# Routed expert layer: row gathers seven tiles ahead, turns four, last layer three behind, and token lists built one slab earlier with GpSimd one-hots

**Trace summary.** One profiled execution on the slowest core, in us unless ns is written; L12 is line 12 of the kernel. 1 busy time (PEld: TensorE's weight loads), 2 busy tenths in 40 slices (PEclk: granted clock), 3 DMA queues, 4 the chain that ended last, 5 costly groups with the idle time before them and its releaser, 6 DMA issues.

```text
span 1646.4 us, 22884 instructions; the slowest of 8 cores (1625.7 to 1646.4 us)
## 1 busy us (share of the span) xinstructions
PE 1504.6 (91%) x7667; PEld 692.0 (42%) x7667; DVE 716.7 (44%) x1291; ACT 362.3 (22%) x541; POOL 414.8 (25%) x378
## 2 busy tenths in 40 slices
PE   4999999868998999989958999996999997999994
PEld 2444444334443444434423444442444443444441
DVE  4998777443554556466721222221222222222221
ACT  4888233132231222211101111110111110111110
POOL 1000000000000000001012555543555543555542
PEclk9999999999999999999988999997999998999997
DMA  9999999897699777999665777799887899877785
GB/s 203 222 210 155 166 111 110 116 256 165 210 200 268 173 211 200 179 177 195 222 207 100 128 129 128 120 264 204 137 128 125 124 266 233 140 134 126 110 186 101
DMA packets 247426, 281.50 MB, mean 171 GB/s; under 512 B 180751, under 2 KB 181135, under 8 KB 244624
## 3 DMA queue, kind: packets, MB, share of 16 engines
q0 software_dynamic: 72352, 146.94, 52.1%
q1 hardware_dynamic: 170352, 124.70, 32.2%
q10 hardware_dynamic: 4608, 8.39, 1.5%
HBM read 612.03 MB, written 115.87 MB: 442 GB/s over the span
## 4 chain that ended last, share of the span: by engine, by line
PE 71%; DMA 13%; DVE 8%; issue 5%; ACT 1%; DVEq 0%; POOL 0%; SPq 0%; ACTq 0%; POOLq 0%
PE PH L673 13%; PE PC L673 13%; PE PA L493 7%; PE PY L689 6%; PE PY L614 5%; PE PC L493 5%; DMA xT<-xT 5%; PE PH L595 5%; PE PH L604 4%; PE ptb L689 3%; PE rt L689 3%; DMA out<-xo,ent_sb 3%; DMA x_cache<-xc 2%; DVE wbuf L765 2%; PE PA L563 2%
## 5 line engine op out<-in xcount | busy, mean ns | idle before, releaser
L406 POOL DMA_INDIRECT w<-we_cache,widx x172 | 172.6, 1004 | 328.8 <-PE PC L673 80.3
L673 PE MATMUL PH<-w,xT 128*128 128x512 bf16 x824 | 199.7, 386 | 50.5 <-DMA xT<-xT 50.3
L493 PE MATMUL PA<-w,xT 128*128 128x512 bf16 x1024 | 234.7, 382 | 3.6 <-DVE w L777 3.6
L1193 ACT ACTIVATE h1s<-PH 128x512 f32<-128x512 f32 x119 | 71.0, 596 | 756.1 <-PE PH L673 555.8
L1030 DVE TENSOR_TENSOR xT<-h1s,PH 128x512 bf16<-128x512 f32 x69 | 47.5, 688 | 364.2 <-PE PH L673 355.4
L673 PE MATMUL PC<-w,xT 128*128 128x512 bf16 x824 | 197.1, 382 | 0.0
L493 PEld LDWEIGHTS PA<-w,xT 128*128 128x128 bf16 x1024 | 98.1, 98 | 120.2 <-issue 9.3
L673 PEld LDWEIGHTS PH<-w,xT 128*128 128x128 bf16 x824 | 81.2, 99 | 151.8 <-issue 57.8
L689 PE MATMUL PY<-w,xT 128*128 128x512 bf16 x560 | 128.2, 382 | 6.4 <-DMA w<-we_cache,widx 6.4
L430 POOL DMA_INDIRECT out<-xo,ent_sb x69 | 110.4, 1601 | 82.5 <-DMA out<-xo,ent_sb 61.9
L673 PEld LDWEIGHTS PC<-w,xT 128*128 128x128 bf16 x824 | 81.4, 99 | 99.9 <-issue 4.8
(11 more groups left out here) (141 smaller groups left out, 1601.8 us busy)
## 6 DMA issues: line engine op xcount, KB each, us to landing
xc<-x SPq DMA_DIRECT2D x64, 512.0 KB, 9.4
x_cache<-xc SPq DMA_DIRECT2D x32, 512.0 KB, 10.6
xo<-x_cache SPq DMA_DIRECT2D x32, 512.0 KB, 7.9
out<-xo SPq DMA_DIRECT2D x32, 512.0 KB, 6.2
we_cache<-ew1t POOLq DMA_DIRECT2D x6, 2048.0 KB, 38.0
we_cache<-ew3t POOLq DMA_DIRECT2D x6, 2048.0 KB, 40.9
we_cache<-ew2t POOLq DMA_DIRECT2D x6, 2048.0 KB, 43.9
ln_cache<-xc ACTq DMA_DIRECT2D x32, 256.0 KB, 9.2
```

Of the source, the lines that this page charges most:

```text
L406: g.indirect_dma_start(out=wb[3 * a + m][:, :], out_offset=None, in_=we_hbm[m][:, :], in_offset=IOA(ap=widx[:, j:j+1], axis=0), bounds_che ...
L493: ins = t.matmul(dst[:, h*512:(h+1)*512], xT_v[:, c, i*128:(i+1)*128], wv[w][:, c, h*512:(h+1)*512], start=(c == 0), stop=(c == KC - 1))
L673: ins = t.matmul(banks[half], xgT[n % 4][:, c, :], wv[3 * a + m][:, c, half*512:(half+1)*512], start=(c == 0), stop=(c == KC - 1))
L1193: s.activation(out=h1s[u % 2][:], in_=H1[b], func=AF.Silu).then_inc(s_silu, 1)
```

**Timings so far.**

| What | Value |
|---|---|
| Time, median of 3 runs | 1653.34 us (1653.21 to 1694.12) |
| Profiled execution, its own time | 1648.02 us |
| Its span on the slowest core (all cores 1625.7 to 1646.4) | 1646.4 us |
| Busy: TensorE / VectorE / ScalarE / GpSimd | 1504.6 / 716.7 / 362.3 / 414.8 us |
| Shared expert's last slab ends, routed layer begins | about 847 us |

**Task.**

```python
# per sequence; LN = layernorm without scale or shift
h = LN(x); q, k, v = h @ Wq, h @ Wk, h @ Wv
gq = sum_s(q * softmax(q / 32)); p = gq * k
gk = sum_s(p * softmax(p / 32))
x = x + q + (gk * v) @ Wr

t = LN(x)
probs = sigmoid(t @ gate_w.T + gate_b)
w, idx = top_k(probs, 2); w = w / (sum(w) + 1e-8)
y = 0
for e in range(6):                       # 1024 -> 1024 -> 1024 each
    h = silu(t @ ew1[e].T) * (t @ ew3[e].T)
    y = y + weight_of(e) * (h @ ew2[e].T)
z = silu(t @ fc1.T) * (t @ fc2.T) @ fc3.T   # shared expert, all tokens
out = x + y + z
```

**Change tried.** The row gathers get eight buffers and are issued seven tiles ahead, the turns get six buffers and go four tiles ahead (the first four within the last slab's instructions of SyncE), and the last layer runs three tiles behind the hidden layer. GpSimd makes the one-hots with 128 single-column compares, before it issues the first weight loads; VectorE keeps the multiplication into `selB`. All eight list sums are in slab 6, and `list_entries` is in slab 7 at its first step.

```diff
-    PART_U = {(NSUB - 2, j): j for j in range(8)}
-    PART_U.update({(NSUB - 1, j): 10 + j for j in range(6)})
-    PART_Y = {(NSUB - 2, 1): 8, (NSUB - 2, 7): 9}
-    SUM_U = {(NSUB - 2, 3): 0, (NSUB - 2, 5): 1, (NSUB - 2, 7): 2,
-             (NSUB - 1, 1): 4, (NSUB - 1, 3): 5, (NSUB - 1, 5): 6, (NSUB - 1, 7): 7}
-    SUM_Y = {(NSUB - 2, 1): 3}
+    N_L = NSUB - 2
+    SUM_U = {j: j - 2 for j in range(2, 8)}
+    SUM_Y = {1: 6, 4: 7}
+    G_AHEAD, T_AHEAD, LAG = 7, 4, 3
...
-        oneh = sb("oneh", [128, 8 * NR], BF16)
+        oneh = [sb(f"oneh{i}", [128, 8 * NR], BF16) for i in range(2)]
...
-        xg = [xT_v[:, i, 0:DM] for i in range(4)]
+        xg = [xT_v[:, i, 0:DM] for i in range(8)]
+        xgT = [xT_v[:, i, DM:2*DM].rearrange("p (c t) -> p c t", c=KC) for i in range(6)]
+        hr = [xT_v[:, i, 2*DM:3*DM] for i in range(6)]
+        hT = [xT_v[:, i, 3*DM:4*DM].rearrange("p (c t) -> p c t", c=KC) for i in range(6)]
...
+                    if n == NSUB - 1:          # SyncE, ahead of the last slab's stores
+                        for m in range(T_AHEAD):
+                            turn_rows(m)
...
-                turn_rows(0)
-                turn_rows(1)
                 for n in range(NR):
-                    if n + 2 < NR:
-                        turn_rows(n + 2)
+                    if n + T_AHEAD < NR:
+                        turn_rows(n + T_AHEAD)
                     turn_hidden(n)
...
+                g.wait_ge(s_slot, 1)           # GpSimd, ahead of the first weights
+                for q in range(8):
+                    ms = slice(8 * q, 8 * q + 8)
+                    if q >= 2:
+                        g.wait_ge(t_list, q - 1)
+                    for m in range(8):
+                        ins = g.tensor_scalar(out=selA[q % 2][:, m, :], in0=iota,
+                                              scalar1=rowv[:, 8*q+m:8*q+m+1], scalar2=None,
+                                              op0=OP.is_equal)
+                    ins.then_inc(g_sel, 1)
+                    for m in range(8):
+                        ins = g.tensor_scalar(out=oneh_v[q % 2][:, m, :], in0=iota[:, 0:NR],
+                                              scalar1=tilev[:, 8*q+m:8*q+m+1], scalar2=None,
+                                              op0=OP.is_equal)
+                    ins.then_inc(g_sel, 1)
...
-                for n in range(4):
+                for n in range(G_AHEAD + 1):
                     rows(n)
...
-                    if n > 0 and n + 3 < NR:
-                        rows(n + 3)
+                    if n > 0 and n + G_AHEAD < NR:
+                        rows(n + G_AHEAD)
...
-                    if n > 1 and nxt(n - 2) is not None:
-                        g.wait_ge(t_y, Y_R0 + 2 * (n - 1))
-                        weights(nxt(n - 2), 2)
+                    if n >= LAG and nxt(n - LAG) is not None:
+                        g.wait_ge(t_y, Y_R0 + 2 * (n - LAG + 1))
+                        weights(nxt(n - LAG), 2)
...
                 for n in range(NR):
                     routed_h(n)
-                    if n >= 2:
-                        routed_y(n - 2)
+                    if n >= LAG:
+                        routed_y(n - LAG)
...
+                def list_values(q):            # VectorE, at steps 0 to 7 of slab 6
+                    ms = slice(8 * q, 8 * q + 8)
+                    v.wait_ge(g_sel, 2 * (q + 1))
+                    v.tensor_tensor(
+                        out=selB[q],
+                        in0=oneh_v[q % 2].unsqueeze(2).to_broadcast([128, 8, NV, NR]),
+                        in1=pay_v[:, ms, :].unsqueeze(3).to_broadcast([128, 8, NV, NR]),
+                        op=OP.mult).then_inc(s_sel, 1)
```

More of the change, by code:

```diff
@@ L126, in build_program @@
         pay = sb("pay_sb", [128, NT * 2 * NV], BF16)
-        rowv, tilev = sb("rowv", [128, NT * 2], BF16), sb("tilev", [128, NT * 2], BF16)
-        oneh = sb("oneh", [128, 8 * NR], BF16)
+        rowv, tilev = sb("rowv", [128, NT * 2], F32), sb("tilev", [128, NT * 2], F32)
+        oneh = [sb(f"oneh{i}", [128, 8 * NR], BF16) for i in range(2)]
         ent = sb("ent_sb", [128, NR], I32)
@@ L188, in build_program @@
         pay_v = pay[:].rearrange("p (m k) -> p m k", k=NV)
-        oneh_v = oneh[:].rearrange("p (m j) -> p m j", m=8)
+        oneh_v = [o[:].rearrange("p (m j) -> p m j", m=8) for o in oneh]
         ident, tri, ones = cbf[:, 0:128], cbf[:, 128:256], cbf[:, 256:384]
@@ L196, in build_program @@
                 for g in range(8)]
-        xg = [xT_v[:, i, 0:DM] for i in range(4)]
-        xgT = [xT_v[:, i, DM:2*DM].rearrange("p (c t) -> p c t", c=KC) for i in range(4)]
-        hr = [xT_v[:, 4 + i, 0:DM] for i in range(4)]
-        hT = [xT_v[:, 4 + i, DM:2*DM].rearrange("p (c t) -> p c t", c=KC) for i in range(4)]
+        xg = [xT_v[:, i, 0:DM] for i in range(8)]
+        xgT = [xT_v[:, i, DM:2*DM].rearrange("p (c t) -> p c t", c=KC) for i in range(6)]
+        hr = [xT_v[:, i, 2*DM:3*DM] for i in range(6)]
+        hT = [xT_v[:, i, 3*DM:4*DM].rearrange("p (c t) -> p c t", c=KC) for i in range(6)]
         lists = rt[:, 0:NV*NR].rearrange("p (k j) -> p k j", k=NV)
@@ L233, in build_program @@
         s_fc = [sem(f"s_fc{i}") for i in range(3)]
-        s_sel, t_list, s_ent = sem("s_sel"), sem("t_list"), sem("s_ent")
+        s_slot, g_sel, s_sel = sem("s_slot"), sem("g_sel"), sem("s_sel")
+        t_list, s_ent = sem("t_list"), sem("s_ent")
         s_we = [[sem(f"s_we{a}{j}") for j in range(3)] for a in range(2)]
-        s_xg = [sem(f"s_xg{i}") for i in range(4)]
+        s_xg = [sem(f"s_xg{i}") for i in range(8)]
         s_yst = sem("s_yst")
-        s_xgT = [sem(f"s_xgT{i}") for i in range(4)]
-        s_hT = [sem(f"s_hT{i}") for i in range(4)]
+        s_xgT = [sem(f"s_xgT{i}") for i in range(6)]
+        s_hT = [sem(f"s_hT{i}") for i in range(6)]
         s_xo = [sem(f"s_xo{i}") for i in range(4)]
@@ L310, in xo_store, with turn_rows, turn_hidden @@
                                 ).then_inc(s_xost[tt], 16)
+                def turn_rows(n):
+                    y.wait_ge(s_xg[n % 8], 16 * (n // 8 + 1))
+                    if n >= 6:
+                        y.wait_ge(t_h3, U_R0 + 2 * (n - 5))
+                    y.dma_start_transpose(out=xgT[n % 6], in_=xg[n % 8]
+                                          ).then_inc(s_xgT[n % 6], 16)
+                def turn_hidden(n):
+                    y.wait_ge(s_hb, U_R0 + 2 * (n + 1))
+                    if n >= 6:
+                        y.wait_ge(t_y, Y_R0 + 2 * (n - 5))
+                    y.dma_start_transpose(out=hT[n % 6], in_=hr[n % 6]
+                                          ).then_inc(s_hT[n % 6], 16)
                 for i in range(NPRO):
@@ L412, in rows @@
                 def rows(n):
-                    if n >= 4:
-                        g.wait_ge(s_xgT[n % 4], 16 * (n // 4))
+                    if n >= 8:
+                        g.wait_ge(s_xgT[(n - 8) % 6], 16 * ((n - 8) // 6 + 1))
                     j = ORD[n]
                     g.indirect_dma_start(
-                        out=xg[n % 4], out_offset=None, in_=ln2_hbm[:, :],
+                        out=xg[n % 8], out_offset=None, in_=ln2_hbm[:, :],
                         in_offset=IOA(ap=ent[:, j:j+1], axis=0),
                         bounds_check=t_bound, oob_is_err=False
-                        ).then_inc(s_xg[n % 4], 16)
+                        ).then_inc(s_xg[n % 8], 16)
                 def add_rows(n):
@@ L464, in _ @@
                         weights(nxt(n), 1)
-                    if n > 1 and nxt(n - 2) is not None:
-                        g.wait_ge(t_y, Y_R0 + 2 * (n - 1))
-                        weights(nxt(n - 2), 2)
-                    if n == 2:
+                    if n >= LAG and nxt(n - LAG) is not None:
+                        g.wait_ge(t_y, Y_R0 + 2 * (n - LAG + 1))
+                        weights(nxt(n - LAG), 2)
+                    if n == LAG:
                         for tt in range(4):
                             g.wait_ge(s_xost[tt], 16 * NSUB)
[L471 to L474, removed]
+                    if n > LAG:
+                        add_rows(n - LAG - 1)
+                for n in range(NR - LAG, NR):
+                    if nxt(n) is not None:
+                        g.wait_ge(t_y, Y_R0 + 2 * (n + 1))
+                        weights(nxt(n), 2)
+                    add_rows(n - 1)
+                add_rows(NR - 1)
                 g.wait_ge(s_yst, 16 * NR)
@@ L651, in _ @@
                             at_place(place(n, U_PLACE[j]))
-                        if (n, j) in SUM_U:
-                            list_sums(SUM_U[n, j])
+                        if n == N_L and j in SUM_U:
+                            list_sums(SUM_U[j])
                     if n == 0:
@@ L661, in _ @@
                             at_place(place(n, Y_PLACE[k]))
-                        if (n, k) in SUM_Y:
-                            list_sums(SUM_Y[n, k])
```

(49 more changed lines are left out.)

**Estimate beforehand.** The prediction took TensorE to bound the kernel. It summed 18 (opening wait) + 14 (two later waits) + 2.5 (one slow matmul restart gone) - 2 (output add) = 32.5 us saved, so about 1621 us, range 1600 to 1642.

**Effect.** New time over old: 1.0252, so slower.

| | Before | After |
|---|---|---|
| Time, median of 4 runs | 1653.28 us | 1696.18 us (1687.76 to 1697.5) |
| Ratio, with its 95% interval | | 1.0252 (1.0198 to 1.0306): slower, though unclear against a mark of 2%, which the interval just includes |
| Span of the eight cores, profiled execution | 1625.7 to 1646.4 us | 1635.6 to 1694.6 us |
| Shared expert ends, mean of the eight cores | 843 us | 885 us |
| Routed layer begins, mean of the eight cores | 866 us | 885 us |

The last three rows are read from the traces of all eight cores; on the slowest core of the kernel before the shared expert ended at 846 us and the first matmul of the routed layer began at 870. Some executions of any of these kernels run at a lower clock on one half of the chip; the ratios, and the means and spreads over the cores, leave them out.

What follows compares the result with a forecast made beforehand.

Steps and rivals of the forecast that it cites:

- 18 us from the 23 us wait at the start of the routed layer: Opening of the routed layer: list, gathers and four turns finish inside the last slab, taking about 18 of 23.4 us.
- the weights queued behind them: Routed layer's opening: some of the 23.4 us wait stays, as the first 6 MB of weights queue behind GpSimd's one-hots.
- The prediction's own other side, 1690 us: Lists: 128 one-hots at about 1004 ns each, 128 us in series, end some 60 us late; about 1690 us, slower 0.07.
- 14 us were expected back from tiles moved ahead: Two later waits (26.9 us): about 1.5 MB moved ahead, 6 us at 264 GB/s; with better order 7 us each.
- One more output add behind the end: Kernel's end: the last-layer lag of three adds one serial output add, costing about 2 us.

**Why the prediction was wrong.**

The forecast was 1621 us, a gain; measured were 1696.18 us against 1653.28 us, slower by 2.5% (2.0 to 3.1%). Two causes of like size make it up: GpSimd's one-hots, which delay the routed layer by 19 us, and weight changes that become uneven, on which the slowest core idles 51 us where none idled more than 29. With the new lists alone the kernel was slower by 1.27% (0.56 to 1.97%), with the deeper gathers, turns and lag alone by 1.52% (0.98 to 2.06%).

**The one-hots were priced at nothing.** The prediction took 18 us from the 23 us wait at the start of the routed layer, and let the new list work run beside the slab; of GpSimd's compares it charged only the weights queued behind them. The wait did vanish, all 23 us of it. But the list work stands in a row with the matmuls: GpSimd makes the one-hots of a group, VectorE multiplies them, and TensorE waits for that in its next step. GpSimd's sixteen narrow compares took 7.18 + 3.46 = 10.6 us per group, where a step of TensorE had 4.65 us (two passes of 1.73 us and a list sum of 1.2), so the shared expert ended at 885 us instead of 843. +42 - 23 = 19 us lost before the routed layer began (means of eight cores). Timeline of the changed kernel, GpSimd and VectorE (start, length, line, tile, count; in brackets the idle time before and what ended it):

```profile
743.00 4.64 POOL L410 TENSOR_SCALAR sel<-cbf_sb,rowv 128x128 bf16<-128x128 bf16 x8
747.63 3.45 POOL L415 TENSOR_SCALAR oneh<-cbf_sb,tilev 128x69 bf16<-128x69 bf16 x8
...
766.81 4.65 POOL L410 TENSOR_SCALAR sel<-cbf_sb,rowv 128x128 bf16<-128x128 bf16 x8 [15.72 <-PE rt L654]
...
774.86 7.18 POOL L410 TENSOR_SCALAR sel<-cbf_sb,rowv 128x128 bf16<-128x128 bf16 x8
782.02 3.46 POOL L415 TENSOR_SCALAR oneh<-cbf_sb,tilev 128x69 bf16<-128x69 bf16 x8
...
775.00 3.12 DVE L1011 TENSOR_TENSOR xT<-oneh,pay_sb 128x2760 bf16<-128x2760 bf16 x1 [8.51 <-POOL oneh L415]
```

VectorE had sat idle 8.51 us until the `oneh` of GpSimd came. GpSimd itself was held once: with two buffers of one-hots it made two groups early and then waited 15.72 us for TensorE's first list sum; the six groups behind that followed each other without a wait. More buffers, or an earlier first sum, were not tried. The 128 compares took 78 us together. That the engine was the greater part of the loss was shown by making the same one-hots on VectorE in the same slab, at the old depths: the shared expert then ended and the routed layer began at 858 us, 25 us sooner than with GpSimd, and the kernel was faster than before by 0.8% (ratio 0.9923, 0.9881 to 0.9965). The other 15 us stayed, so doing all list work in one slab has a price of its own, smaller than the wait that it saves.

**The way to slower was named, and mis-sized.** The prediction's own other side, 1690 us, had each compare cost about 1004 ns (its row is that of the weight loads' issue; a gather's took 1.00 us too), 128 us in all, and the lists end 60 us late. The compares took 78 us and the shared expert ended 42 us late. That the measured 1696 us lie near 1690 is luck: it took the loss at the weight changes, which that side did not have.

**At the weight changes, 14 us were expected back from tiles moved ahead.** The step reckoned the DMA as saturated until the wait ends, so that bytes moved ahead are time won at 264 GB/s. That was wrong already of the kernel before: 264 GB/s is the mean of a slice of 41 us, and on its slowest core the first of these waits ended at 1132.15 us, with 320 GB/s from 1100 to 1120 us but only 112 in the last 10 us. The end of the wait, and the DMA from 1122 to 1132 us, of that core:

```profile
1132.15 3.57 PE L673 MATMUL PH<-w,xT 128*128 128x512 bf16 x8 [16.42 <-DMA xT<-xT]
...
DMA packets 1690, 1.12 MB, mean 112 GB/s; under 512 B 1557, under 2 KB 1557, under 8 KB 1666
```

So not the bytes alone set the end of the wait. In the changed kernel the gain came on some cores: one idled 5.6 us at the two changes, against 21.9 before. On others the rate did not stay: on the slowest it was 55 GB/s from 1130 to 1150 us, with weights still due, and TensorE idled 51 us. The time is that of the slowest core, and it took the worst of eight. Tried one by one on the kernel before, gathers seven ahead cost 1.0% (0.8 to 1.2%), a lag of three 0.5% (0.2 to 0.9%), turns four ahead with gathers five nothing (-0.3 to 0.5%). With the last, the mean of the eight spans fell by 5 us, so something of the expected gain is there, but the cores ran 35 us apart instead of 23. With the turns at two instead of four the changed kernel lost 1.6% (1.0 to 2.2%) instead of 2.5%, so beside gathers at seven the turns may have a share.

My reading of the gathers, which is argued and not shown, from the traces of one core with gathers three and seven ahead: gathered just in time, the rows of a turn come out of GpSimd's queue behind the weights, so the turn starts when the weights are through. Gathered early, the turn starts beside the last matrices. SyncE's instruction for one turn then lasted 21.55 us where it lasted 1.32 before, the turn landed 47.3 us after its issue, and turns and weights shared 86 GB/s (1130 to 1150 us) instead of 253 (1110 to 1130 us). In the run with turns four and gathers five ahead, a lead of one gather over the turn as before, there was hardly any time below 70 GB/s with weights on the way (0.2 us a core, against 16.5 with gathers alone at seven), which fits. It was not tried by gating the turns by hand, and it does not explain all: with the one-hots on VectorE five cores had up to 18 us of such time at the old depths, and some 45 us earlier on the same core, with gathers three as with seven ahead, SyncE's instruction for a turn lasted 24.6 us beside the weights, and the DMA moved 337 and 314 GB/s. What starts such a slow stretch stays open. The Trainium skill, page "DMA: Bandwidth & Descriptors", section "Queues, rings and completion order", says that each DMA engine goes round its queues packet by packet. The trace shows turns and weights in progress at the same time, as that has it, but the fall of the sum, here to a third, is not in the rule.

**The end.** One more output add behind the end was put at 2 us; the time from the last matmul to the end was 15 to 19 us over the cores before and 17 to 22 us after. That held, but it is not all that the lag of three costs: alone it made the kernel 0.5% slower, some 9 us, though the mean of the spans fell by 3 us.

**What to carry to other kernels.**

Price work that is moved to another engine by its own rate per step of the work that waits for it: GpSimd, busy for a quarter of the kernel before, was still the slowest link with 10.6 us against TensorE's 4.65, and its many narrow instructions were dear (0.58 us for 128 columns, still 0.43 us for 69). Before bytes are priced at a rate, look whether the rate holds to the end of the wait: a slice of 41 us at 264 GB/s hid a last 10 us at 112. When a late transfer is moved early, ask what its lateness kept apart; here a gather just in time may have been what kept transposes from running beside large loads. Where the metric is the slowest of eight cores, look at the spread of the cores, because a change can shorten the best core and lengthen the time.

**What the runs showed of the hardware.**

- GpSimd compares a column with a row of 128 bf16 elements on 128 partitions in 0.58 us (4.64 us for eight) and with 69 in 0.43 us (3.45 us for eight). VectorE's wide form did the same eight in 1.22 and 0.73 us.
- Eight compares of GpSimd took 7.18 us instead of 4.64 us in each of the five groups where VectorE's multiplication of two SBUF operands (3.12 us) ran beside them, 2.5 us more; the compares behind it, without that multiplication beside them, kept their 3.46 us. The Trainium skill, page "SBUF — State Buffer", section "Who interferes with whom", says that a VectorE instruction with both inputs in SBUF contends with a GpSimd instruction that reads there, and that the ports that the two engines share are an exclusive lock. These numbers agree, as GpSimd lost 2.5 of the 3.1 us.
- Turns by DMA and weight loads in packets of 16 KB can fall together to 55 GB/s over 20 us with the DMA engines counted busy (changed kernel, slowest core). They need not: beside a turn that held SyncE for 24.6 us the DMA moved 337 GB/s in the kernel before.
- The length of SyncE's instruction for a turn is not the time of the turn: with gathers seven ahead one of 21.55 us landed 47.3 us after its issue.
